# Splitting one expert's second weights into fp16 halves during the attention, in place of an fp32 product

**Profile.** How to read it: one execution, slowest core, us unless ns; L and a number is a source line. 1 busy time by engine, 2 the same in 40 slices (tenths; PEclk the granted TensorE clock), 3 DMA queues, 4 the chain that set the end, 5 groups by cost and what they waited for, 6 DMA issues and landing times.

```text
span 259.5 us, 6894 instructions; the slowest of 8 cores (255.7 to 259.5 us)
## 1 busy us (share of the span) xinstructions
PE 229.1 (88%) x2872; PEld 173.0 (67%) x2872; DVE 199.7 (77%) x371; ACT 180.9 (70%) x368; POOL 60.2 (23%) x80
## 2 busy tenths in 40 slices
PE   6779999799888999799978899999988798788894
PEld 2346545467666569799978697979754566554582
DVE  4458735947796887999979999898967799956441
ACT  4379527839976567988878888787964899852230
POOL 1100794226720000000000000000069999000000
PEclk9999999979999999999999999999999999999999
DMA  7993659999999344999999999999997000000001
GB/s 170 299 333 124 144 145 271 171 349 351 309 314 211 81 153 100 288 324 312 316 350 327 333 338 341 330 327 330 283 234 210 0 3 3 0 4 0 3 0 32
DMA packets 10173, 53.28 MB, mean 205 GB/s; under 512 B 1640, under 2 KB 1768, under 8 KB 4638
## 3 DMA queue, kind: packets, MB, share of 16 engines
q1 hardware_dynamic: 10142, 52.84, 67.7%
HBM read 48.20 MB, written 0.20 MB: 186 GB/s over the span
## 4 chain that ended last, share of the span: by engine, by line
PE 48%; DVE 25%; ACT 9%; DMA 8%; SPq 4%; issue 4%; POOLq 0%; POOL 0%; ACTq 0%; DVEq 0%
PE psum L585 35%; DVE shared L1241 6%; DVE negmax L1324 5%; DVE W L1241 5%; DMA shared<-in_ctx 4%; DMA stage<-in_wk 4%; PE psum L846 3%; SPq L473 3%; PE psum L717 2%; ACT W L1013 2%; PE psum L793 2%; DVE KT L1241 2%; ACT shared L1078 2%; ACT shared L1068 1%; PE psum L731 1%
## 5 line engine op out<-in xcount | busy, mean ns | idle before, releaser
L1013 ACT ACTIVATE W<-stage 128x512 f16<-128x512 f32 x112 | 62.7, 621 | 13.2 <-DMA stage<-in_w 7.5
L1241 DVE SCALAR_TENSOR_TENSOR W<-stage,W 128x512 f16<-128x512 f32 x100 | 62.9, 689 | 7.2 <-ACT W L1013 7.1
L585 PE MATMUL psum<-ctxH,W 128*128 128x361 f16 x192 | 35.2, 331 | 3.5 <-DVE ctxH L1495 3.5
L554 POOL TENSOR_TENSOR rstd<-ve,mhalf 100x1 f32<-100x1 f32 x4 | 2.5, 631 | 142.6 <-DVE ve L1273 125.6
L1324 DVE TENSOR_REDUCE negmax<-psum 100x1 f32<-100x722 f32 x32 | 28.8, 902 | 7.9 <-PE psum L705 7.9
L585 PE MATMUL psum<-xT,W 128*128 128x100 f16 x672 | 32.5, 207 | 1.1 <-issue 0.8
L585 PE MATMUL psum<-W,ctxH 128*128 128x512 f16 x144 | 32.9, 379 | 0.0
L585 PEld LDWEIGHTS psum<-xT,W 128*128 128x128 f16 x672 | 31.2, 97 | 2.0 <-issue 0.9
L1068 ACT ACTIVATE shared<-psum,negmax 100x722 f32<-100x722 f32 x32 | 27.9, 872 | 4.8 <-DVE negmax L1324 4.6
L717 PE MATMUL psum<-small,shared 100*128 100x100 f32 x192 | 23.7, 259 | 8.4 <-DVE shared L1241 6.6
L585 PEld LDWEIGHTS psum<-ctxH,W 128*128 128x128 f16 x192 | 19.2, 102 | 16.4 <-issue 6.3
(11 more groups left out here) (138 smaller groups left out, 320.2 us busy)
## 6 DMA issues: line engine op xcount, KB each, us to landing
stage<-in_w SPq DMA_DIRECT2D x32, 1024.0 KB, 9.2
Kst<-KT SPq DMA_DIRECT2D x48, 90.2 KB, 6.2
W<-in_w SPq DMA_DIRECT2D x3, 1024.0 KB, 15.6
stage<-in_wq SPq DMA_DIRECT2D x2, 1024.0 KB, 10.3
stage<-in_wv SPq DMA_DIRECT2D x2, 1024.0 KB, 10.1
stage<-in_wo SPq DMA_DIRECT2D x2, 1024.0 KB, 13.1
shared<-in_ctx SPq DMA_DIRECT2D x4, 361.0 KB, 8.0
stage<-in_wk SPq DMA_DIRECT2D x4, 256.0 KB, 6.3
```

The lines of the kernel that those rows point to most:

```text
L585: ins = mm(out, lhs[i][k == 2], rhs[i][k == 1], start=first and i == 0 and k == 0, stop=last and i == n - 1 and k == 2)
L1013: nc.scalar.activation(out[:, 0, :], src, copy, scale=W_SCALE)\
L1241: return v.scalar_tensor_tensor(out, src, scale, high, ALU.mult, ALU.subtract)
```

**Old kernel.**

| what | value |
|---|---|
| median of 3 runs | 265.44 us (264.81 to 265.88) |
| the profiled execution's own time | 262.69 us |
| its span, slowest of 8 cores | 259.5 us (255.7 to 259.5) |
| TensorE matmul busy | 229.1 us, 88% |
| VectorE busy | 199.7 us, 77% |
| ScalarE busy | 180.9 us, 70% |
| GpSimd busy | 60.2 us, 23% |
| share of the last chain: TensorE / VectorE / ScalarE / DMA | 48% / 25% / 9% / 8% |
| fp32 product of the first expert's second weights, share of that chain | 3% |

**Reference program.**

```python
x = x + _L0_xattn_ref(_layernorm(x), ctx, w_q, w_k, w_v, w_o)      # 16 heads of 32
x = x + _L0_ffn_ref(_layernorm(x), gate_w, balance_bias, w1, w2)   # 8 experts, hidden 1024
x = x + _L1_xattn_ref(_layernorm(x), ctx, ctx, Wq, bq, ...)        # 16 heads of 32, biases
x = x + _L1_ffn_ref(_layernorm(x), Wg, ln_scale, ln_bias, W1, b1, W2, b2)  # hidden 128
...
# _L0_ffn_ref
h = jax.nn.silu(jnp.einsum('td,ehd->teh', xf, w1))
expert_out = jnp.einsum('teh,edh->ted', h, w2)
out = jnp.einsum('te,ted->td', comb, expert_out)    # comb: weights of the two best experts, 0 elsewhere
```

**Change tried.** The first expert's second weights (two units) go into the common stream, right after the first weights of expert 1; they are split and multiplied like all others, and the hidden rows of that expert get high and low halves too. One of the two units is of the deep way, and the splits of both are in the later steps of the first attention. The four pieces of the second layer's key weights are split at steps 2 and 3, not 1 and 2, and the first key parts are computed a step later. The stack of the second layer's keys stays behind load number 10, which in the new numbering is two units earlier in the stream.

```diff
-RAW_STEPS = [("w1", 0), ("w2", 0)]
-RAW_UNITS = [(name + "_0", e, half) for name, e in RAW_STEPS for half in range(2)]
+RAW_UNITS = 2
...
-WAY.update({n: "deep" for n in [5, 6, NS - 3]})
+WAY.update({n: "deep" for n in [5, 6, 7, NS - 3]})
...
-IN_ATT0, IN_TAIL, AFTER_TAIL = 4, 7, RING_UNIT[9] + 2
+IN_ATT0, IN_TAIL, AFTER_TAIL = 4, 9, RING_UNIT[9] + 2
...
-ATT0_AT = (0, 2, 2, 1, 1, 1, 1, 1, 1, 1, 1, 0, 0, 0, 0, 0, 0, 0)
+ATT0_AT = (0, 0, 2, 2, 1, 1, 1, 1, 1, 1, 2, 2, 2, 1, 1, 1, 1, 0)
...
-        RAW_AT = {7: (0,), 8: (1,), 9: (2, 3)}
+        RAW_AT = {7: (0,), 8: (1,)}
...
-        FIRST_PART = {4: 0, 6: 1, 8: 2, 12: 3, NH + 1: 4}
+        FIRST_PART = {5: 0, 7: 1, 9: 2, 12: 3, NH + 1: 4}
...
-            def output_raw():
-
-                pe.wait_ge(h_gated, 1)
...
-                        ins = mm(psum[:, Y_BANK, c * TQ:(c + 1) * TQ], w[:, j % 4, c * P:(c + 1) * P],
-                                 hs[:, 0, j * TQ:(j + 1) * TQ], start=j == 0 and c == 0, stop=False)
...
             def output(e):
-
-                if e == 0:
-                    output_raw()
-                else:
-                    pe.wait_ge(h_lo, e)
-                for j in range(HT) if e > 0 else ():
+
+                pe.wait_ge(h_lo, e + 1)
+                for j in range(HT):
...
                 if name == "w1":
                     split(GATED_PIECES[p])
-                    if e > 0:
-                        hidden_high(e)
+                    hidden_high(e)
```

More of the change, by code:

```diff
@@ L65, in weight_stream @@
     last = [("wq1", None, 0)] + w1 + [("wo1", None, 0)] + w2
-    rest = [unit for unit in rest if (unit[0][:2], unit[1]) not in RAW_STEPS]
+    rest = rest[RAW_UNITS:]
     return first + [("wk1", None, 0)] + rest + last
@@ L72 @@
 ATT_UNIT = [[STREAM.index(("w" + k + str(layer), None, 0)) for k in "kqvo"] for layer in range(2)]
-RING_UNIT = [RAW_UNITS.index(unit) - len(RAW_UNITS) if unit in RAW_UNITS else STREAM.index(unit)
-             for unit in ((name + "_0", e, half) for name, e in FFN_STEPS for half in range(2))]
+RING_UNIT = [n - RAW_UNITS if n < RAW_UNITS else STREAM.index((name + "_0", e, half))
+             for n, (name, e, half) in enumerate((name, e, half) for name, e in FFN_STEPS for half in range(2))]
 FFN1_UNIT = [STREAM.index((name, None, half)) for name in ("w1_1", "w2_1") for half in range(2)]
@@ L298, in build @@
         first_in = [sem(f"first_in{c}") for c in range(C)]
-        raw_in = [sem(f"raw_in{k}") for k in range(len(RAW_UNITS))]
+        raw_in = [sem(f"raw_in{k}") for k in range(RAW_UNITS)]
         hi_act, scaled_act, hi_dve = sem("hi_act"), sem("scaled_act"), sem("hi_dve")
@@ L311, in build @@
         ln_out = [sem(f"ln_out{n}") for n in range(4)]
-        ts_ps = [sem(f"ts_ps{n}") for n in range(4)]
-        ts_hi, ts_lo = ([sem(f"{w}{n}") for n in range(3)] for w in ("ts_hi", "ts_lo"))
+        ts_ps, ts_hi, ts_lo = ([sem(f"{w}{n}") for n in range(4)] for w in ("ts_ps", "ts_hi", "ts_lo"))
         ts_f = {n: sem(f"ts_f{n}") for n in (1, 3)}
@@ L405, in raw_place @@
                 return hidden_all[:, 0:UNIT]
-            return W[:, SLOT[n - len(RAW_UNITS)], :, :].rearrange("p s n -> p (s n)").bitcast(fp32)
+            return W[:, SLOT[RING_UNIT[n]], :, :].rearrange("p s n -> p (s n)").bitcast(fp32)
         def piece(n, k):
@@ L457, in load_raw @@
             def load_raw(k):
-                name, e, half = RAW_UNITS[k]
                 if k == 0:
                     sp.wait_ge(qst_ps[0], 4)
-                place_free(sp, k - len(RAW_UNITS))
-                sp.dma_start(raw_place(k), a[name][e][:, half * UNIT:(half + 1) * UNIT]).then_inc(raw_in[k], 16)
+                sp.dma_start(raw_place(k), a["w1_0"][0][:, k * UNIT:(k + 1) * UNIT]).then_inc(raw_in[k], 16)
             def stack_k(layer, i):
@@ L836, in gate_spread, with output @@
                     last.then_inc(gate_ps, 1)
-            def output_raw():
-                pe.wait_ge(h_gated, 1)
+            def output(e):
+                pe.wait_ge(h_lo, e + 1)
                 for j in range(HT):
[L842 to L845, removed]
-                        ins = mm(psum[:, Y_BANK, c * TQ:(c + 1) * TQ], w[:, j % 4, c * P:(c + 1) * P],
-                                 hs[:, 0, j * TQ:(j + 1) * TQ], start=j == 0 and c == 0, stop=False)
-                    if j % 4 == 3:
-                        ins.then_inc(ffn_used, 1)
-            def output(e):
-                if e == 0:
-                    output_raw()
-                else:
-                    pe.wait_ge(h_lo, e)
-                for j in range(HT) if e > 0 else ():
                     n = STREAM.index(("w2_0", e, j // 4))
@@ L865, in output @@
                                     [tuple(hc[:, e % 2, s, j, :] for s in range(2))],
-                                    False, e == NE - 1 and j == HT - 1 and c == C - 1)
+                                    e == 0 and j == 0 and c == 0, e == NE - 1 and j == HT - 1 and c == C - 1)
                     if j % 4 == 3:
@@ L1100, in silu @@
                 act.wait_ge(ffn_used, HIDDEN_DONE[e])
[L1101 to L1104, removed]
+                if e >= 2:
+                    act.wait_ge(h_lo, e - 1)
                 nc.scalar.activation(hs[:, e % 2, :].rearrange("p (b n) -> p b n", b=2),
@@ L1454, in hidden_gate @@
                 h = hs[:, e % 2, :].rearrange("p (j t) -> p j t", j=HT)
[L1455 to L1459, removed]
+                v.tensor_tensor(h, h, gateB[:, e, :].unsqueeze(1).broadcast_to([P, HT, TQ]), ALU.mult).then_inc(h_gated, 1)
             def hidden_low(e):
-                dve.wait_ge(h_hi, e)
+                dve.wait_ge(h_hi, e + 1)
                 v.tensor_tensor(hc[:, e % 2, 1, :, :].rearrange("p j t -> p (j t)"), hs[:, e % 2, :],
@@ L1542, in _ @@
                     split(GATED_PIECES[p])
-                    if e > 0:
-                        hidden_low(e)
+                    hidden_low(e)
                 if p < NSTEPS - 1:
```

**Outcome.** Change in run time: +1.3%.

The change made the kernel slower: 268.73 us (267.55 to 269.39) against 265.12 us (264.19 to 265.88), four runs each; ratio 1.0131, 95% interval 1.0067 to 1.0195. That is 3.6 us more. The profiled execution took 267.55 us with a span of 265.8 us. Ratios are taken from the fast executions of each kernel, since a few executions, with some cores at a mean granted clock under 0.9, take up to some 20 us longer.

The account below looks back on a forecast made before the run. It took ScalarE and VectorE to bound the later attention steps, TensorE (DMA also busy) the expert loop. Attention 2.7 us more, loop 0.7 us less: 2.0 us slower, 267.3 us, range 263.8 to 269.8 us.

Parts of the forecast that it names:

- The product becomes 2.9 us shorter: Expert loop, first expert's second product: 7.39 us in fp32 becomes 4.46 us as three fp16 products.
- It starts 2.2 us later: Before that product: high half 0.87 us on ScalarE, low half 0.99 us on VectorE, each behind two pieces.
- 0.7 us is left of the shorter product: Expert loop: 2.9 us shorter product, started about 2.2 us later, leaves a gain of 0.7 us.
- The late pieces cost 4.0 us: Attention: steps 13 to 16 cost 2.4 us; five more pieces in steps 10 to 12 cost 1.6 us.
- Splitting the key weights a step later gives 1.3 us back: Attention step 1: loses ScalarE's 1.11 us key-weight wait and 1.28 us of low halves, together counted as 1.3 us.
- The loop cannot win the delay back: Expert loop: weight transfers start again only when the attention ends, so the attention's delay of 2.7 us stays.

Follow-up runs that it names:

- the later steps alone: Kernel before with only the key-weight splits, first key parts and following expert 1 pieces one step later: 260.09 us, ratio 0.9902.
- the filled kernel: Changed kernel plus 14 unread matmuls on a free bank before the first expert's second product: 263.88 us, ratio to before 1.0042.
- the kernel with thin pieces: Changed kernel with the eight new weight pieces cut from 512 columns to 8, the rest left unsplit: 274.81 us, ratio 1.0454.

**Why the prediction was right, and where it missed.**

**The main cause.** The kernel became 3.6 us slower because the eight weight pieces that it adds to the later attention steps cost more than its one gain brings, and because it runs at a lower granted clock. The pieces, split in steps 11 to 16, cost 3.7 us: with the idle time before the product filled in both, the kernel took 263.88 us with full pieces and 260.17 us with pieces of 8 columns (4.1 us by the ratios). Splitting the key weights and computing the key parts a step later gains 2.6 us: alone on the kernel before it gave a ratio of 0.9902. The fp16 product itself brought nothing that is left at the end: with thin pieces and the idle time filled the kernel took 260.17 us, and with the later steps alone 260.09 us. These three are measured on one chip. The rest, 2.4 us, is the step from the filled kernel (ratio 1.0042) to the changed one (1.0131) on another chip. It goes with a lower clock, 0.965 to 0.967 in the mean over the cores in all four executions against 0.987 to 0.991 in nine of the ten of the filled kernel. The wait of 3.44 us before the product brings a part of that, the 0.50 around the product; that it brings the rest is not shown. Summed, -2.6 + 3.7 + 0.1 + 2.4 = 3.6 us. The terms are differences between neighbouring kernels, so that they add up is no proof of any of them.

- *The product becomes 2.9 us shorter.* The forecast took 4.46 us for it against 7.39 us. With the clock at full speed it is 4.42 us. In the changed kernel it took 6.02 us on core 0 and 5.7 to 7.1 us on the others. The forecast had priced it at the full clock.
- *It starts 2.2 us later, because a high and a low half and two pieces stand ahead of it.* The delay was right: TensorE's idle time went from 1.33 to 3.44 us. What was missed is that the idle time was counted as time lost once, and the clock was put at nothing. After the 3.44 us the granted clock was 0.50 (1.2 GHz) around the product on all eight cores. With the wait filled by 14 matmuls the product took 4.42 us on all 16 cores profiled, with full and with thin pieces. The Trainium skill, "TensorE: Matmul & The Clock Gate", section "HAM oscillation — how this bites in real kernels", tells that a wait between bursts of matmuls brings the engine back to half rate; this trace agrees (0.72 mean clock at 112 to 118 us), but not on every core: in the kernel with thin pieces two of eight cores had the same wait and kept 1.00. The slow product itself delayed little, as the third SiLU came only 0.2 us later than in the filled kernel (15.7 against 15.5 us after the first). The dearer loss is the level 0.81. From about 154 us it held for some 16 us on the four cores of one die, and for shorter or later stretches on the others. On the other chip, the kernel with thin pieces had four or more cores at a mean clock under 0.9 in all five executions without the 14 matmuls (274.81 us) and none in four executions with them (260.17 us); its trace shows them at 0.81. But the changed kernel was at 0.81 on all eight cores at 40 to 56 us as well, long before this wait, and lost 1.5 us there.
- *At the full clock, 0.7 us is left of the shorter product.* That was about right. From the first SiLU to the end the kernel with thin pieces and the wait filled needed 151.9 us, and the kernel with the later steps alone, which keeps the fp32 product, 152.9 us, in one profiled execution each. The 0.7 us that the thin pieces still cost in the attention steps (14.0 against 13.3 us) are about as much, which fits the timed runs, where the two are equal.
- *The late pieces cost 4.0 us.* Measured 3.7 us, so the size was right, but in part by luck. The sum priced nine pieces, where eight are new and the ninth is an old one that moves from step 9 to step 10. Full ScalarE and VectorE account for 1.5 us between the 10th and the 16th exponential. Another 1.8 us came just behind, where the granted clock dropped to 0.50 on seven of eight cores with full pieces and on none with thin ones. The one that kept its clock took 13.5 us for that stretch; another took 16.0 us. This clock loss was in no term of the forecast.
- *Splitting the key weights a step later gives 1.3 us back.* Mis-sized by half: it measured 2.6 us. The forecast counted ScalarE's wait and a pair of low halves. The runs showed two other things: the order in step 4, where scores no longer wait behind a key part, and a fall to 0.50 at 52 to 56 us on three cores of the kernel before, which is gone.
- *The loop cannot win the delay back.* It was argued from the transfers, and no run isolates it. With thin pieces and the wait filled, the loop was 1.9 us shorter up to the eighth SiLU than with the later steps alone (67.8 against 69.7 us), and 0.9 us of that was gone again by the end (84.1 against 83.2 us).

The forecast of 267.3 us was right in direction and nearly in size (268.73 us), with errors on both sides that partly cancel: the gain of the later steps 1.3 us too small, and a clock loss of some 2.4 us left out. That these nearly cancel is luck.

What stays open: what makes the 2.4 us of clock in the changed kernel, and why an idle time can bring 0.81 and not only 0.50. In the kernel with thin pieces core 1 went to 0.81 at about 120 us without any stretch at 0.50 before it, and core 4 kept its full clock after the same wait. How much idle time the place tolerates was not tried. The changed kernel was not timed on the second chip, nor the filled one on the first; either would have settled how much of the loss is the chip's.

**What to carry to other kernels.**

When work is put ahead of a product on other engines, price the wait that it makes for TensorE twice: once as time, and once as the clock that may be lost for what follows. An experiment that fills the wait with matmuls on a free bank tells the two apart, if the kernel with and without them runs on the same chip in the same rounds: here the pair on one chip was clear, and the pair over two chips was not. And before adding work to a pipeline whose step is full on two engines, look for a part that can simply move to where an engine waits: here moving the key work one step gained 2.6 us, and the product that the change was about left at most about 1 us.

**What the runs showed of the hardware.**

The traces show a third granted level, 0.81, beside 0.50 and 1.00, with TensorE busy. It lasted from some 5 us on cores 4 to 7 of the changed kernel to the rest of the run, over 140 us, on six cores of the kernel with thin pieces, and it hit some cores and not others in one execution. The Trainium skill, "TensorE: Matmul & The Clock Gate", section "Seeing it yourself", tells of a peak-current limit at 13/16 of the clock (81.2%, 1.95 GHz) that takes a whole die once three of its cores run dense matmuls. The level agrees with the trace, at 0.81. The spread over the die does not: in the profiled run with thin pieces cores 6 and 7 had mean clocks of 0.884 and 0.887 while cores 4 and 5 of the same die had 1.000 and 0.987, and the measurement decides. Nor was it there in the twin with 14 more matmuls, whose loop is as dense (785 matmuls in 42 us on core 0, against 793 on core 4 of the other at full clock).

A wait of 3.44 us in TensorE was followed by 0.50 on 14 of the 16 cores profiled with it and on none of the 16 with the wait filled. The clock fell to 0.50 after shorter waits too: after 1.94 us on core 2 of the kernel before, and at the end of the attention on core 4 of the filled kernel, where no wait was over 1.1 us.
